# Silu and its transpositions in pieces at the seam, and denominators read by ScalarE in the last turn

### Which function is being tuned?

```python
xn = layernorm(x)                                  # (4, 512, 128)
# linear branch, 64 heads of 64; the products run over the heads of one token
q = relu(xn @ Wq) * 64 ** -0.5                     # (4, 512, 64, 64), indices i d
k = relu(xn @ Wk)                                  # indices i d
v = xn @ Wv                                        # indices j d
kv = einsum('bsid,bsjd->bsdj', k, v)
out = einsum('bsid,bsdj->bsij', q, kv)
q_norm = einsum('bsid,bsd->bsi', q, k.sum(axis=2))
s = (out / (q_norm[..., None] + 1e-6)).reshape(4, 512, 4096) @ Wo + bo
# gate branch: two layers of windowed attention and a gated feed-forward
g = silu(two_layers(xn))                           # (4, 512, 128)
result = x + s * g
```

### Which lines change?

In the first stage, silu is one ScalarE instruction before and three after: sequences 0 and 1 whole, sequences 2 and 3 in columns 0 to 255, and then columns 256 to 512 of these two. The first two are issued once all units but one are done, the third once the last is done; it stands behind ScalarE's copy of the first half of `gate`. TensorE transposes the 8 chunks of sequences 0 and 1 behind the first piece, 2 chunks behind the second and 6 behind the third. In the second stage, for the 16 units of the last turn alone, ScalarE adds the epsilon to the denominators and writes `denom`, in place of VectorE, which waits for it before its reciprocal. `denom` has four places instead of two.

```diff
--- before.py
+++ after.py
@@ -341,6 +341,7 @@
             return half * FC, FC + half
 
         STEPS = range(-LEAD, TILES + 2 * UT - 1)
+        silu = wqkv[:, :, :].rearrange("p l n -> p (l n)")[:, 0:BATCH * EDGE].rearrange("p (b s) -> p b s", b=BATCH)
 
         @block.sync
         def _(sp):
@@ -593,10 +594,13 @@
                 if unit_of(s, "var") is not None:
                     spread_deviation(unit_of(s, "var"))
 
-            act.wait_ge(unit_done, FFN_UNITS)
-            silu = wqkv[:, :, :].rearrange("p l n -> p (l n)")[:, 0:BATCH * EDGE].rearrange("p (b s) -> p b s", b=BATCH)
-            nc.scalar.activation(silu[:, :, 0:SEQ + 1], res[:, :, 0:SEQ + 1], ACT.Silu).then_inc(silu_ready, 1)
+            act.wait_ge(unit_done, FFN_UNITS - 1)
+            for b, cols in ((0, slice(0, SEQ + 1)), (2, slice(0, FC))):
+                nc.scalar.activation(silu[:, b:b + 2, cols], res[:, b:b + 2, cols], ACT.Silu).then_inc(silu_ready, 1)
             for g in range(2):
+                if g == 1:
+                    act.wait_ge(unit_done, FFN_UNITS)
+                    nc.scalar.activation(silu[:, 2:4, FC:SEQ + 1], res[:, 2:4, FC:SEQ + 1], ACT.Silu).then_inc(silu_ready, 1)
                 act.wait_ge(gate_turned, g + 1)
                 nc.scalar.activation(gate[:, 8 * g:8 * g + 8, 0:HALF], psum[:, g, :].rearrange("p (c n) -> p c n", n=HALF),
                                      ACT.Copy).then_inc(gate_ready, 1)
@@ -1103,16 +1107,25 @@
                     pe.wait_ge(w1_ready, unit_place(u)[0] + 1)
                     hidden(u, 1, g_filled)
 
-            pe.wait_ge(silu_ready, 1)
-            silu = wqkv[:, :, :].rearrange("p l n -> p (l n)")[:, 0:BATCH * EDGE].rearrange("p (b s) -> p b s", b=BATCH)
-            for c in range(CHUNKS):
+            def turn_gate(c):
                 for up in range(2):
                     rows = slice(up * HALF, (up + 1) * HALF)
                     first = (c % 4) * P + up
                     last = nc.tensor.transpose(psum[:, 2 * up + c // 8, (c % 8) * HALF:(c % 8 + 1) * HALF],
                                                silu[rows, c // 4, first:first + P], ident[rows, rows])
-                if c % 8 == 7:
-                    last.then_inc(gate_turned, 1)
+                return last
+
+            pe.wait_ge(silu_ready, 1)
+            for c in range(CHUNKS // 2):
+                last = turn_gate(c)
+            last.then_inc(gate_turned, 1)
+            pe.wait_ge(silu_ready, 2)
+            turn_gate(8)
+            turn_gate(12)
+            pe.wait_ge(silu_ready, 3)
+            for c in (9, 10, 11, 13, 14, 15):
+                last = turn_gate(c)
+            last.then_inc(gate_turned, 1)
 
 
 def linear_branch(nc, keep, x, wo, bo, out):
@@ -1160,7 +1173,7 @@
         k_acc = sb("k_acc", [P, GH // 2, 2 * WT])
         fold = sb("fold", [P, HALF])
         k_sum = sb("k_sum", [P, WT])
-        denom = sb("denom", [P, 2, 2, GT])
+        denom = sb("denom", [P, 4, 2, GT])
         recip = sb("recip", [P, 2, 2, GT])
         x_back = sb("x_back", [P, 2, 2, DIM])
         y_sb = sb("y_sb", [P, 2, DIM])
@@ -1176,7 +1189,7 @@
         filled = {kind: sem(f"{kind}_filled") for kind in PER}
         taken = {kind: sem(f"{kind}_taken") for kind in PER}
         fold_ready, k_added, ksum_ready = sem("fold_ready"), sem("k_added"), sem("ksum_ready")
-        denom_ready, recip_ready = sem("denom_ready"), sem("recip_ready")
+        denom_ready, act_denom_ready, recip_ready = sem("denom_ready"), sem("act_denom_ready"), sem("recip_ready")
         y_filled, y_taken, y_chain = sem("y_filled"), sem("y_taken"), sem("y_chain")
         o_ready, stored = sem("o_ready"), sem("stored")
         block = ctx.enter_context(nc.Block())
@@ -1270,6 +1283,13 @@
                 nc.scalar.activation(q_s[:, :, g * GH:(g + 1) * GH], by_head("q", g).rearrange("p n s -> p s n"),
                                      ACT.Relu).then_inc(taken["q"], 1)
 
+            def take_last_denominators(g):
+
+                act.wait_ge(filled["out"], done("out", TURNS, g))
+                act.wait_ge(recip_ready, done("out", TURNS, g) - 4)
+                nc.scalar.activation(denom[:, g % 4], by_token(g)[:, :, :, LD], ACT.Identity, bias=keep["lin_eps"][:, 0:1]) \
+                    .then_inc(act_denom_ready, 1)
+
             def take_y(c):
                 act.wait_ge(y_filled, c + 1)
                 if c:
@@ -1284,6 +1304,9 @@
                 if t < TURNS:
                     for g in range(NG):
                         take_q(t, g)
+                else:
+                    for g in range(NO):
+                        take_last_denominators(g)
                 if t:
                     take_y(t - 1)
 
@@ -1320,10 +1343,13 @@
 
                 unit = done("out", t, g)
                 dve.wait_ge(filled["out"], unit)
-                nc.vector.tensor_scalar(denom[:, g % 2], by_token(g)[:, :, :, LD], keep["lin_eps"][:, 0:1], None, ALU.add) \
-                    .then_inc(denom_ready, 1)
-                dve.wait_ge(denom_ready, unit)
-                nc.vector.reciprocal(recip[:, g % 2], denom[:, g % 2]).then_inc(recip_ready, 1)
+                if t == TURNS:
+                    dve.wait_ge(act_denom_ready, g + 1)
+                else:
+                    nc.vector.tensor_scalar(denom[:, g % 4], by_token(g)[:, :, :, LD], keep["lin_eps"][:, 0:1], None, ALU.add) \
+                        .then_inc(denom_ready, 1)
+                    dve.wait_ge(denom_ready, unit)
+                nc.vector.reciprocal(recip[:, g % 2], denom[:, g % 4]).then_inc(recip_ready, 1)
                 dve.wait_ge(recip_ready, unit)
 
             def take_out(t, g):
```

### Where does the old version spend its time?

How to read it: one execution, slowest core, us unless ns; L and a number is a source line. 1 busy time by engine, 2 the same in 40 slices (tenths; PEclk the granted TensorE clock), 3 DMA queues, 4 the chain that set the end, 5 groups by cost and what they waited for, 6 DMA issues and landing times.

```text
span 947.5 us, 36866 instructions
## 1 busy us (share of the span) xinstructions
PE 851.2 (90%) x16904; PEld 655.9 (69%) x16904; DVE 565.9 (60%) x981; ACT 430.7 (45%) x969; POOL 378.3 (40%) x465
## 2 busy tenths in 40 slices
PE   2487889999689999887889999999999999999977
PEld 1244555555355555553687999989999898998967
DVE  7868768888558888754538164472634627256280
ACT  1268658787478788864133314143140422404100
POOL 6566646666266666420005125070340704306000
PEclk9789979999889999999899999999999999999997
DMA  7003200000000000000620000000000000000000
GB/s 227 1 2 147 122 1 2 2 1 2 1 1 2 1 2 1 2 2 0 142 54 4 3 15 3 4 16 3 15 4 4 15 3 15 3 8 11 3 9 7
DMA packets 12522, 20.38 MB, mean 22 GB/s; under 512 B 3236, under 2 KB 11216, under 8 KB 11728
## 3 DMA queue, kind: packets, MB, share of 16 engines
q1 hardware_dynamic: 12368, 18.03, 6.5%
HBM read 16.98 MB, written 1.05 MB: 19 GB/s over the span
## 4 chain that ended last, share of the span: by engine, by line
PE 48%; DVE 2%; issue 0%; POOL 0%; POOLq 0%; ACT 0%; DVEq 0%
PE psum L1380 19%; PE psum L1432 13%; PE psum L1389 9%; PE psum L1418 7%; DVE o_s L1334 1%; PE psum L1404 1%; DVE k_acc L1299 1%; DVE recip L1326 0%; DVE denom L1323 0%; DVE v_s L1315 0%; POOLq L1147 0%; POOL y_sb L1243 0%; POOL y_sb L1241 0%; ACT y_sb L1277 0%; DVEq L1298 0%
## 5 line engine op out<-in xcount | busy, mean ns | idle before, releaser
L1380 PE MATMUL psum<-xn_t,lin_w 128*64 128x128 f16 x6144 | 179.6, 220 | 2.8 <-issue 2.6
L1380 PEld LDWEIGHTS psum<-xn_t,lin_w 128*64 128x64 f16 x6144 | 174.2, 111 | 7.7 <-issue 4.6
L1315 DVE TENSOR_TENSOR v_s<-psum,k_sum 128x1024 f32<-128x1024 f32 x64 | 78.4, 1225 | 137.8 <-PE psum L1380 132.9
L1234 POOL TENSOR_TENSOR k_acc<-k_acc,v_s 128x1024 f32<-128x1024 f32 x49 | 115.9, 2365 | 94.4 <-ACT v_s L1264 89.5
L1432 PE MATMUL psum<-wo_sb,o_s 64*128 64x128 f32 x2048 | 125.1, 279 | 2.6 <-DVE o_s L1334 2.6
L1432 PEld LDWEIGHTS psum<-wo_sb,o_s 64*128 64x128 f32 x2048 | 119.5, 192 | 5.8 <-DVE o_s L1334 2.7
L1241 POOL TENSOR_TENSOR y_sb<-y_sb,bo_sb 128x256 f32<-128x256 f32 x8 | 5.8, 730 | 278.2 <-ACT y_sb L1277 278.2
L529 ACT ACTIVATE prob<-psum,negmax,rn 128x128 f32<-128x128 f32 x256 | 113.1, 465 | 3.9 <-POOL negmax L410 2.7
L1270 ACT ACTIVATE q_s<-psum 128x1024 f32<-128x1024 f32 x64 | 65.5, 1023 | 75.6 <-PE psum L1380 75.6
L1389 PE MATMUL psum<-xn_t,lin_w 128*128 128x256 f16 x768 | 96.6, 279 | 1.1 <-PEq L174 1.1
L1334 DVE TENSOR_TENSOR o_s<-psum,recip 128x512 f32<-128x512 f32 x128 | 88.5, 691 | 4.4
(11 more groups left out here) (148 smaller groups left out, 1273.1 us busy)
## 6 DMA issues: line engine op xcount, KB each, us to landing
wo_sb<-in_L_attn_Wo SPq DMA_DIRECT2D x2, 2048.0 KB, 17.6
lin_w<-in_L_attn_Wq SPq DMA_DIRECT2D x1, 2048.0 KB, 7.9
lin_w<-in_L_attn_Wk SPq DMA_DIRECT2D x1, 2048.0 KB, 13.0
lin_w<-in_L_attn_Wv SPq DMA_DIRECT2D x1, 2048.0 KB, 17.4
wqkv_sb<-in_L_ffn_wqkv SPq DMA_DIRECT2D x2, 768.0 KB, 5.2
lin_w<-in_L_attn_x SPq DMA_DIRECT2D x2, 512.0 KB, 6.2
lin_w<-rotary SPq DMA_DIRECT2D x1, 1024.0 KB, 7.3
x_back<-in_L_attn_x SPq DMA_DIRECT2D x8, 128.0 KB, 2.3
```

Of the source, the lines that this page charges most:

```text
L1234: nc.gpsimd.tensor_tensor(k_acc[:, :, :], k_acc[:, :, :], k_parts[n], ALU.add).then_inc(k_added, 1)
L1315: nc.vector.tensor_tensor(v_s[:, :, g * GH:(g + 1) * GH], by_head("v", g).rearrange("p n s -> p s n"), k_sum[:, :].unsqueeze(2).broadcast_ ...
L1380: last = nc.tensor.matmul(by_head(kind, g)[h * HALF:(h + 1) * HALF, n, :], weight(WEIGHT[kind], i, a), xn_t[:, b, t, h, :], start=(k == 0) ...
```

### What were the times without the change?

| What | Value |
|---|---|
| time, median of 3 runs | 950.05 us (947.72 to 952.42) |
| the profiled execution | 949.35 us, span 947.5 us, mean granted TensorE clock 0.964 |
| TensorE matmul busy | 851.2 us (90%) |
| TensorE weight load busy | 655.9 us (69%) |
| VectorE busy | 565.9 us (60%) |
| ScalarE busy | 430.7 us (45%) |
| GpSimd busy | 378.3 us (40%) |
| seam, two copies of ScalarE into `gate` (line 601) | 1.10 us from 455.86 us |
| seam, two copies of VectorE into `gate` (line 878) | 1.29 us from 455.86 us |
| seam, last addition to `res` (line 748) | 0.69 us from 452.42 us |
| last turn, scaling of one unit (line 1334) | 0.69 us each, the start of one to that of the next 1.09 to 1.10 us |

### Faster or slower?

The kernel now needs 0.69% less time.

The kernel took 942.12 us in the median of 20 runs (938.66 to 948.64), against 949.43 us (944.84 to 953.60) of the kernel before in 20 runs. The ratio is 0.9931, 95% interval 0.9915 to 0.9947: 6.6 us less, between 5.0 and 8.1 us. The ratio is estimated from all the runs; the two medians alone differ by 7.3 us. The profiled execution took 940.17 us, with a span of 938.3 us and a mean granted clock of 0.974.

What follows compares the result with a forecast made beforehand. At the seam TensorE waits with nothing else to do, and in the last turn VectorE sets the pace. 950.05 - 1.6 - 3.8 = 944.6, and a little for a better clock: 944.3 us, range 941.0 to 947.3 us.

Steps and rivals of the forecast that it cites:

- Last turn, 3.8 us: Second stage's last turn: epsilon addition off VectorE saves 0.25 us for each of 16 units, less some latency: 3.8 us.
- Seam, 1.6 us: Between the stages: 3.1 us of silu and transpositions removed, 0.95 and about 0.5 us remain against it: gain 1.6 us.
- The clock: Last output projection: denser products may shorten its 17.48 us or merely move it; counted nothing, then a little: 944.6 to 944.3.
- My upper bound: Last output projection: up to 2.4 us shorter from denser products, against the pace of earlier projections.
- The reason that I gave for the clock in the projection: Last output projection: part runs at 0.50 of the clock after a stretch in which TensorE was idle nearly half the time.
- The rival: Half clock over the whole last projection: about 30 us instead of 17.48, total 957 us; slower by over 0.5% given 0.04.

### Why was the prediction right, and what it had wrong about the clock?

The main cause of the measured gain is the last turn: VectorE, which set the pace there, was rid of one small instruction per unit, and the last projection started 3.84 us sooner after the first product. The seam adds 1.58 us in the trace. I had forecast 944.3 us, from 1.6 us at the seam and 3.8 us in the last turn, with 0.3 us for the clock. Measured were 942.12 us and a gain of 6.6 us (5.0 to 8.1).

- **Last turn, 3.8 us.** The step: 16 units times the 0.25 us that the addition of the epsilon held VectorE, less a little at the first unit, and TensorE would still not be the limit. It held. From the first product to the last projection it is 14.61 us instead of 18.45 us, 3.84 us less, at a pace of 0.83 us instead of 1.10 us. With the denominators alone changed the kernel took 0.9957 of before (0.9935 to 0.9980), about 4.1 us less. With ScalarE's part kept and VectorE's addition put back, it took 1.0000 of before (0.9974 to 1.0027), so the gain is what VectorE no longer does and not that ScalarE does something.
- **What ScalarE pays.** Its read of 8 denominators takes 0.267 us, VectorE's took 0.218 us: slower by itself, but off VectorE's path and a unit ahead. The Trainium skill, on the page "ScalarE: Activation LUTs", section "What ACT_TABLE_LOAD costs", gives about 280 ns and 0.833 ns per element for an ACTIVATE with a bias from memory. That would be an estimate of 0.287 us, and the trace, with 0.267 us, about agrees.
- **Seam, 1.6 us.** The step: three quarters of silu and half of the transpositions move behind TensorE's last unit, a copy of ScalarE gets in ahead of the last piece, and the tail stays. It held to within 0.02 us: 3.46 us from the last addition to the next stage's first matmul, instead of 5.04 us, again 3.46 us with the seam changed alone. The timed gain of the seam alone was 0.9988 (0.9961 to 1.0016), so the trace shows it and the timing alone does not. No table load stands between silu, the copy and silu in the trace. By the Trainium skill, "ScalarE: Activation LUTs", section "Table sets: the hidden batching unit", a copy is in every set, and by that rule the trace agrees.
- **The clock, too small in the profile.** The step: the 17.48 us of the last projection might get shorter by up to 2.4 us if the denser products helped TensorE's clock; I wrote that I count nothing for it, and then took off 0.3 us. In the profile it got shorter by 2.92 us, to 14.56 us, all at the full clock of 2.4 GHz. My upper bound was too low, since it went by earlier projections, which take 3.77 us per 64 matmul records (902.67 to 906.44 us in the kernel before), while the last one takes 3.64 us per 64 at the full clock. Before, TensorE was at the half level, 1.2 GHz, for the projection's first 6 us. How much of this an average execution gets is not shown: the timed gain of 6.6 us less the 5.4 us of the two other terms leaves 1.1 us, with an uncertainty of 1.6 us. So the 0.3 us may still be right for the time, and that the forecast total came close is no proof of it.
- **The reason that I gave for the clock in the projection was wrong.** The step: the half clock there follows from the stretch of products in which TensorE was idle nearly half of the time. The runs do not bear it out. With wider product matmuls TensorE was busy for 78% of them and the projection still ran partly at the half clock (16.17 us). The wait just ahead of the projection, in which TensorE has nothing at all, fits all nine kernels that were profiled: with 1.28, 1.76 and 1.80 us the projection took 14.56 us, with 2.14, 2.38, 2.57, 2.59 and 2.59 us it took 16.19, 16.17, 16.19, 17.00 and 17.48 us; in the ninth it was filled. Filling it in the kernel before with five matmuls of 0.91 us each, with the products left at 59% busy, gave 14.56 us. Lengthening it in the changed kernel from 1.76 to 2.57 us gave 16.19 us. The faster VectorE shortens this wait too, since it is the time of its last scalings. Each of these is one profile of one kernel, so the order is shown and a boundary is not, and the timed totals of the two runs that changed the wait (0.9998 with it filled, 0.9951 with it lengthened) are too coarse to confirm the price.
- **What the idle share does go with.** Within the products the clock fell to the half level for over 3 us in three of the four profiled kernels whose products were those of the kernel before (1.10 us per unit, matmuls of 65 columns), with waits of 1.03 us at most between the pairs of units. It did so in none of the five others. It cost nothing there, since VectorE set the pace. That it did not come in one of the four shows that something beside the products has a part in it; what that is stays open.
- **The rival.** The strongest way to the other side that I named, the half clock over the whole last projection and 957 us, did not come. A half clock just behind the seam costs little: with the seam alone changed, the stretch behind the seam ran at the full clock, and from there to the last turn it took 449.3 us. In the changed kernel the clock behind the seam was at the half level for about 3 us, and the same stretch took 448.4 us.

### What carries over to other kernels?

Where one engine sets the pace through several small instructions per unit, price each by the start of the next, not by its length, and give one that reads early to an idle engine: here 0.25 us times 16 units, 4.0 us, of which 3.84 us arrived. Then look at what stands right behind such a chain: if TensorE waits there with nothing to do before a long dense run, shortening the last waits can give back more than their own length, here up to 2.92 us in the profile beside 0.8 us. Work that fills such a wait must be no longer than it: filling of 4.56 us in a wait of 2.59 us left no gain that the timing shows. And a gain of 1.6 us in 950 us is read from the trace, since the timing could not set it apart from nothing here.

### What did the runs show of the hardware?

- Executions of the same kernel differ by 10 us, and the clock goes with it: of the 20 runs of the changed kernel, the fastest (938.66 us) had a mean granted clock of 0.981, the slowest (948.64 us) 0.962. The stretch up to the last addition to `res`, ahead of what the change saves, ended between 451.33 and 455.64 us in the nine profiles: at 451.33 to 452.62 us in the five with the full clock from 434 to 448 us, and at 453.16 to 455.64 us in the four with about 10 us at the half level there. With the seam alone changed it ended at 453.24 us, and the clock was at the half level from 434.7 to 444.9 us:

```profile
436.00:440.00 4.00, 3.22 (x10) 0.50 0.00 0
440.00:449.00 9.00, 7.38 (x13) 0.73 0.00 0
```

- In windows of 1 us the granted clock read 0.50 or 1.00 and something between only where it changed. The Trainium skill, "TensorE: Matmul & The Clock Gate", section "Part 1: The HAM clock gate", describes the clock of one busy core as either of these two levels, and by that rule the trace agrees.
- The half clock can begin after the idle time. With wider matmuls and with the lengthened wait, the wait itself still shows 1.00, and the fall comes in the projection's first microseconds, although TensorE is dense by then. With the seam alone changed it comes within the wait, at about 922.8 us, 1.7 us ahead of the projection. So the cost can be seen at matmuls that come after the idle time.
- Sixteen more small matmuls per unit made TensorE stand still seven times in the last turn, for 0.83 to 1.93 us, with nothing released by another engine, 10.2 us in all. Matmuls of 100 instead of 65 columns, without a further instruction, cost nothing that the timing shows (0.9992, 0.9972 to 1.0013).
